# State space: VectorE multiplies the inputs with B for one quarter in eight, in GpSimd's place

## What was changed

VectorE does the multiply of quarter 6, between its product with C for quarter 3 and its scan of quarter 4; GpSimd does the other seven. The new semaphore own_done counts VectorE's multiplies, and dBu_done counts GpSimd's, now seven to a sequence.

```diff
+DVE_INPUTS = 6
@@ broadcast_bc (loading B and C)
-                    wait_apart(sp, dBu_done, SCANS * (b - 1))
+                    wait_apart(sp, dBu_done, (SCANS - 1) * (b - 1))
+                    wait_apart(sp, own_done, b - 1)
@@ mamba_dve
             def scan(b, j, q):
                 n = SCANS * b + q
                 dve.wait_ge(dA_done, n + 1)
-                dve.wait_ge(dBu_done, n + 1)
+                if q == DVE_INPUTS:
+                    dve.wait_ge(own_done, b + 1)
+                else:
+                    dve.wait_ge(dBu_done, (SCANS - 1) * b + q + (1 if q < DVE_INPUTS else 0))
...
+            def own_inputs(b, j):
+
+                h, quad = DVE_INPUTS // QUADS, DVE_INPUTS % QUADS
+                dve.wait_ge(du_done, b + 1)
+                dve.wait_ge(b_loaded[j], 8 * b - 8 * j + 16)
+                dve.wait_ge(scan_done, SCANS * b + DVE_INPUTS - RING_IN + 1)
+                nc.vector.tensor_tensor(dBu[DVE_INPUTS % RING_IN], b_all[j][:, SG * quad:SG * (quad + 1), :],
+                                        du_s[:, h, :].unsqueeze(1).to_broadcast([P, SG, SEQ]), ALU.mult).then_inc(own_done, 1)
@@ batch of mamba_dve
                 times_c(b, j, 3)
+                own_inputs(b, j)
                 if odd:
                     weight_sum(r)
                 scan(b, j, 4)
@@ input_rate of mamba_pool
-                ge(pool, dBu_done, SCANS * bb)
+                ge(pool, dBu_done, (SCANS - 1) * bb)
+                ge(pool, own_done, bb)
@@ batch of mamba_pool
                 if sends:
                     send(tile, 2)
-                inputs(b, j, 6)
                 if sends and j == 0:
                     send(tile, 1)
                 if sends:
                     send(tile, 3)
                 inputs(b, j, 7)
```

More of the change, by code:

```diff
@@ L404, in post_ln_stack @@
         dA_done, dBu_done = sem("decay_ready"), sem("input_ready")
+        own_done = sem("dve_input_ready")
         scan_done, hc_done, sum_done = sem("scanned"), sem("state_times_c"), sem("states_summed")
```

## The computation

```python
def _selective_scan(u, dt, A, Bm, Cm, D):
    dA = jnp.exp(dt[..., None] * A)
    dBu = (dt * u)[..., None] * Bm[:, :, None, :]

    def combine(e1, e2):
        a1, b1 = e1
        a2, b2 = e2
        return (a2 * a1, a2 * b1 + b2)
    _, h = jax.lax.associative_scan(combine, (dA, dBu), axis=1)
    y = jnp.einsum('blds,bls->bld', h, Cm)
    return y + u * D
```

## Where the time went without the edit

| | |
|---|---|
| median of 3 runs | 3335.59 us (3333.76 to 3344.41) |
| profiled execution, its own time | 3333.85 us |
| its span in the profile | 3332.0 us |
| mean granted TensorE clock | 0.961 |
| busy over the span | PE 85%, DVE 70%, ACT 58%, POOL 50% |
| scan (L1544), DVE | 256 times, 2286 ns each |
| product with C (L1554), DVE | 256 times, 1219 ns each |
| inputs times B (L1996), POOL | 256 times, 2358 ns each |

### Its profile

How to read it: one execution, slowest core, us unless ns; L and a number is a source line. 1 busy time by engine, 2 the same in 40 slices (tenths; PEclk the granted TensorE clock), 3 DMA queues, 4 the chain that set the end, 5 groups by cost and what they waited for, 6 DMA issues and landing times. The chain is left out here.

```text
span 3332.0 us, 64147 instructions
## 1 busy us (share of the span) xinstructions
PE 2846.4 (85%) x18106; PEld 2202.2 (66%) x18106; DVE 2346.0 (70%) x4679; ACT 1919.9 (58%) x4840; POOL 1656.8 (50%) x1454
## 2 busy tenths in 40 slices
PE   6999999999899999958888888888886399999975
PEld 4666666666588888846566665666564299999961
DVE  3666666666624234339999999999998477777767
ACT  3666666666554444437767677676774155555543
POOL 1111111111145345426788888888887444444431
PEclk9999999999999999979999999999999699999987
DMA  9333333333000000023343434334342522222236
GB/s 253 88 87 87 87 87 87 87 89 86 1 1 0 0 0 0 0 76 143 123 173 129 176 124 172 129 136 169 125 177 84 160 65 63 65 65 64 66 102 182
DMA packets 269493, 317.39 MB, mean 95 GB/s; under 512 B 31951, under 2 KB 238811, under 8 KB 261120
## 3 DMA queue, kind: packets, MB, share of 16 engines
q1 hardware_dynamic: 252544, 281.58, 27.7%
q0 software_dynamic: 16896, 35.17, 3.1%
HBM read 193.36 MB, written 115.97 MB: 93 GB/s over the span
## 5 line engine op out<-in xcount | busy, mean ns | idle before, releaser
L906 PE MATMUL ps<-arena,cst 128*128 128x256 f32 x2048 | 523.9, 401 | 128.7 <-DVE arena L1554 127.9
L1996 POOL TENSOR_TENSOR arena<-arena 128x1024 f32<-128x1024 f32 x256 | 602.7, 2358 | 31.8 <-DVE ps L1544 22.2
L1544 DVE TENSOR_TENSOR_SCAN ps<-ps,arena 128x1024 f32<-128x1024 f32 x256 | 585.3, 2286 | 10.3 <-ACT ps L1264 5.1
L906 PEld LDWEIGHTS ps<-arena,cst 128*128 128x128 f32 x2048 | 394.1, 198 | 242.8 <-DVE arena L1554 172.9
L1325 ACT ACTIVATE arena<-ps,arena 128x128 f32<-128x128 f32 x1088 | 310.5, 369 | 301.0 <-PE ps L1025 301.0
L2139 POOL DMA_INDIRECT results<-arena x272 | 274.9, 1011 | 314.6 <-DVE arena L1807 193.5
L1264 ACT ACTIVATE ps<-arena 128x255 f32<-128x255 f32 x1024 | 425.9, 462 | 0.8
L1096 ACT ACTIVATE arena<-ps,arena 128x128 f32<-128x128 f32 (+1 forms) x1024 | 343.6, 437 | 2.5 <-DVE arena L1380 2.5
L1025 PE MATMUL ps<-arena 128*128 128x128 f32 x2176 | 294.3, 279 | 40.5 <-DVE arena L1783 38.7
L1554 DVE TENSOR_TENSOR arena<-ps,arena 128x1024 f32<-128x1024 f32 x256 | 312.1, 1219 | 4.7 <-PE ps L906 0.2
L1380 DVE TENSOR_REDUCE arena<-ps 128x4 f32<-128x512 f32 (+1 forms) x256 | 245.0, 957 | 87.2 <-PE ps L682 80.3
(11 more groups left out here) (215 smaller groups left out, 5432.9 us busy)
## 6 DMA issues: line engine op xcount, KB each, us to landing
arena<-bc_rows SPq DMA_DIRECT2D x64, 2048.0 KB, 9.9
gathered<-arena SPq DMA_DIRECT2D x130, 560.0 KB, 8.0
arena<-gathered SPq DMA_DIRECT2D x272, 70.0 KB
arena<-results SPq DMA_DIRECT2D x16, 1024.0 KB, 5.6
results<-arena POOLq DMA_INDIRECT x272
arena<-L_attn_x SPq DMA_DIRECT2D x32, 128.0 KB, 2.2
x_tok<-arena SPq DMA_DIRECT2D x32, 128.0 KB, 2.0
late<-x_tok SPq DMA_DIRECT2D x16, 256.0 KB, 2.7
```

The source lines that it names most:

```text
L906: last = nc.tensor.matmul(y_ps[h], ident, hc[q % RING_OUT][:, s, :], start=False, stop=quad == QUADS - 1 and s == SG - 1)
L1544: nc.vector.tensor_tensor_scan(dA_ps[q % 2].rearrange("p s l -> p (s l)"), dA_ps[q % 2].rearrange("p s l -> p (s l)"), dBu[q % RING_IN].re ...
L1996: nc.gpsimd.tensor_tensor(dBu[q % RING_IN], b_all[j][:, SG * quad:SG * (quad + 1), :], du_s[:, h, :].unsqueeze(1).to_broadcast([P, SG, SEQ ...
```

## On the chip

The kernel now needs 1.5% more time.

The changed kernel takes 3386.25 us (median of 4 runs, 3377.39 to 3391.39), the kernel before 3334.68 us (4 runs). The ratio is 1.0146, 95% interval 1.0116 to 1.0175: 51.6 us slower. The prediction was 3357 us, with a range of 3331 to 3378. The profiled execution took 3388.2 us, its span is 3386.4 us, and the mean granted clock of TensorE is 0.949, after 0.961.

A forecast was written before the change was run, and what follows sets the result against it. The prediction took VectorE to bound the state-space stage. It added 16 x (1.14 work + 1.6 collision - 1.3 idle) = +23 us, less a little for earlier rstd, and nothing for the other 16: 3357 us, range 3331 to 3378.

The forecast's parts named there:

- VectorE sets the time in this stage: State-space stage: VectorE is almost unbroken and its scan never waits for GpSimd, so GpSimd's spared 2.36 us a sequence shortens nothing.
- 36 us of work: VectorE's added multiply of 128x1024 float32, 32 times at 1.14 us, priced from the product with C of the same size.
- 1.3 us of idle time per sequence: VectorE behind scan 4: waits for TensorE of 8.7 and 18.8 us over some 20.5 sequences, expected to swallow added work.
- the two waits for TensorE: VectorE's waits behind scan 4, 8.7 us and 18.8 us over some 20.5 sequences; neither depends on the new multiply.
- a little: Unsized deduction from the +23 us, for GpSimd's rstd coming earlier.
- will wait for GpSimd in odd sequences: New multiply after quarter 3's product meets GpSimd's input 7: wait of 1.2 to 2 us, say 1.6; none in even sequences.
- 16 x (1.14 + 1.6 - 1.3) = +23 us: Odd sequences: multiply's work plus wait for GpSimd, less idle time behind scan 4; nothing for the other 16.
- The strongest way to the other side: No collision, multiply vanishes in the two waits, GpSimd's rstd comes 0.2 us a sequence earlier: 3330 us.

## Looking back

### Why the prediction was wrong

The main cause of the 51.6 us: in every odd sequence VectorE's new multiply meets a GpSimd multiply that is already running and waits 1.1 us or more for it (1.33 us on average), and these waits cost more than twice their length (54.6 us for 23.6 us of them, two in even sequences included). For behind each TensorE stands idle, in most odd sequences for 3.3 us or more (1.8 before), and is then, in 15 of the 16, granted only the 1.2 GHz level for its next several us. With one wait that lets VectorE go first, the kernel took 3331.7 us against 3386.3, which puts the collision and all that follows from it at 54.6 us. Over the first 31 sequences the mean granted clock was 0.96 before the change, 0.93 after it and 0.96 with that wait.

Point by point:

- *VectorE sets the time in this stage, and what GpSimd is spared shortens nothing.* Right. GpSimd's busy time fell by 75 us, and the kernel became slower; made to wait for VectorE, 60.7 us in 18 places, it cost nothing.
- *36 us of work vanish in 1.3 us of idle time per sequence, VectorE's waits for TensorE behind the scan; alone they would cost nothing.* Right in the total, only in part in the place. With the collision away, VectorE's idle time over 31 sequences fell from 61.6 to 29.5 us, and the time was that of the kernel before (ratio 0.999, interval 0.998 to 1.0). But over the stage the two waits for TensorE gave only about 21 us of this; some 12 us came from the wait for GpSimd's rstd, 13.6 us before and 2.0 after, for which the prediction took off only "a little".
- *The multiply has two inputs in SBUF and will wait for GpSimd in odd sequences, by 1.2 to 2 us, not in even ones.* Right in kind and place, a little large: 2336 ns at the median against 1215 ns with the collision away, a wait of 1.12 us at the median and 1.33 on average, and 1.22 us for the multiply in 14 of the 16 even sequences. The Trainium skill, SBUF — State Buffer, Who interferes with whom, says that a VectorE instruction with two SBUF inputs contends with a GpSimd instruction that reads SBUF. The same page of the Trainium skill, section SBUF: two separate sides, says that the one that starts first holds the shared ports for its whole length. The trace agrees: in one odd sequence VectorE issued 1.27 us ahead of the end of GpSimd's multiply and took 2.35 us, and with the order turned round its multiply took 1.22 us.
- *So the sum is 16 x (1.14 + 1.6 - 1.3) = +23 us.* This is the step that failed. It charges the hold with its own length and lets the idle time of 1.3 us be subtracted from it. By that sum, with the measured mean of 1.33 us, the change would have cost 19 us. The term left out is TensorE's clock. VectorE's hold is TensorE's idle time: in one odd sequence the granted clock was 0.50 over 5 us (the 1.2 GHz level), soon after 3.32 us without work; the next projection took 3.67 us and not 1.94, the router's small products 1.41 and not 0.79, and VectorE's wait at the gate, 2.53 us, was longer than the 1.27 us that it had waited for GpSimd. One pair of an odd and an even sequence had a multiply of 2.82 us but kept the clock at 1.00: it took 68.2 us, and the one in which the clock fell 71.5. With the same hold, but TensorE kept busy through it by matmuls of no use, the clock stayed at 1.00 and the kernel took 3342.9 us: 43.4 us came back although nothing was done to the hold. With those matmuls and the collision away as well it took 3340.0 us, so with TensorE kept busy the collision costs 2.9 us and not 54.6. With a hold of the same length made of VectorE's own work, and no collision, it took 3381.3 us. The Trainium skill, TensorE: Matmul & The Clock Gate, section HAM oscillation, describes this for waits on DMA: TensorE idles between groups of matmuls, is throttled, and begins the next group slow. The trace agrees for idle time that VectorE made, with two limits: the clock fell only after TensorE had begun again (work from 1967.36 us, 0.76 from 1968 to 1969 us, then 0.50), and behind one gap of 3.80 us it did not fall.
- *The strongest way to the other side, 3330 us, is no collision.* That is what the kernel with GpSimd's wait is, at 3331.7 us.

The whole range was built on the collision's length. The trace of before already had the sign: the matmuls that sum the states took 379 ns at the median but up to 796 ns, and the granted clock from 1780 to 2480 us was 0.96 and not 1.00, so it already fell now and then. After the change it was 0.92.

What stays open is how the 54.6 us split exactly. The 2.9 us that the collision costs with TensorE kept busy may be too small as its direct part, since the extra matmuls have a price of their own (8.3 us where there is no collision) and may hide some of it. And the clock fell in the kernel before too: a pair of sequences without a fall took 66.2 us there (from 1783.8 us) and 67.9 on average, against 68.2 without a fall and 71.6 on average after the change. Nor does a run show why the clock stayed up behind one gap of 3.80 us and fell behind most of 3.3 us.

### What to carry to other kernels

When work moves to an engine that feeds TensorE, price the hold twice: once for its own length against the idle time there, and once for the idle time that TensorE gets from it, at the half-clock duration of what comes next. It is worth ordering a multiply with two SBUF inputs on VectorE against GpSimd's long instructions by a semaphore, with the engine that has slack told to wait; here that one line was worth 54.6 us.

### What the runs showed of the hardware

Waits of 23.6 us in all on VectorE cost 54.6 us, through two engines: 3.4 us for each pair of sequences. With a hold as long or longer, a pair took 68.2 us where TensorE's clock stayed at its full level and 71.5 us where it fell. And adding 3.6 us of useless matmuls to each odd sequence but the last made the kernel 43.4 us faster, although TensorE was the engine that VectorE was waiting for.
